# Four moves in the program order of a state-space stage: a logarithm, two row operations and a silu

**Profile.** One profiled execution on the slowest core, in us unless ns is written; L12 is line 12 of the kernel. 1 busy time (PEld: TensorE's weight loads), 2 busy tenths in 40 slices (PEclk: granted clock), 3 DMA queues, 4 the chain that ended last, 5 costly groups with the idle time before them and its releaser, 6 DMA issues. The chain is left out here.

```text
span 3877.6 us, 71418 instructions
## 1 busy us (share of the span) xinstructions
PE 3317.8 (86%) x25436; PEld 2329.2 (60%) x25505; DVE 2725.9 (70%) x4099; ACT 2214.4 (57%) x4247; POOL 2786.3 (72%) x1790
## 2 busy tenths in 40 slices
PE   3777877887887899999999999999999999547776
PEld 1333443443344677777777777777777777435553
DVE  4888888888895566766676667666766676785541
ACT  5778878887883455555555555555555555104443
POOL 3776777676674687877787788778887888107886
PEclk9999999999998899999999999999999999877887
DMA  3000000000100000000000000000000000103444
GB/s 123 28 28 33 27 27 25 35 27 22 38 28 1 17 7 2 7 7 7 4 4 7 7 4 4 7 7 7 2 7 7 7 1 7 36 1 65 88 82 71
DMA packets 75414, 88.47 MB, mean 23 GB/s; under 512 B 17696, under 2 KB 56224, under 8 KB 75040
## 3 DMA queue, kind: packets, MB, share of 16 engines
q1 hardware_dynamic: 56736, 69.82, 5.9%
q0 software_dynamic: 18432, 14.95, 2.7%
HBM read 68.23 MB, written 16.52 MB: 22 GB/s over the span
## 5 line engine op out<-in xcount | busy, mean ns | idle before, releaser
L1041 POOL TENSOR_SCALAR b_probs<-b_probs,b_inv 128x512 f32<-128x512 f32 x1024 | 1586.1, 1567 | 396.6 <-DVE b_inv L1198 394.9
L1077 ACT ACTIVATE b_probs<-b_s_ps,b_neg_max 128x512 f32<-128x512 f32 x1024 | 695.1, 693 | 682.1 <-DVE b_neg_max L1193 682.1
L341 POOL TENSOR_TENSOR choice_place<-a_h,a_c_row 128x1024 f32<-128x1024 f32 x256 | 546.0, 2138 | 255.2 <-DVE a_h L684 246.7
L1193 DVE TENSOR_REDUCE b_neg_max<-b_s_ps 128x2 f32<-128x1024 f32 x512 | 601.9, 1217 | 91.0 <-PE b_s_ps L1355 91.0
L684 DVE TENSOR_TENSOR_SCAN a_h<-key_home,a_drive 128x1024 f32<-128x1024 f32 x256 | 585.5, 2287 | 33.8 <-DVE a_drive L679 1.0
L780 PE MATMUL a_y_ps<-choice_place,a_ident_f 128*128 128x512 f32 x1024 | 523.6, 636 | 71.1 <-POOL choice_place L341 46.7
L1367 PE MATMUL b_pt_ps<-attention_ident,b_probs 128*128 128x128 f32 x4096 | 558.5, 279 | 9.8 <-POOL b_probs L1041 9.6
L1355 PE MATMUL b_s_ps<-b_k_t,b_q_t 64*128 64x256 f32 x4096 | 512.8, 390 | 20.7 <-issue 18.7
L1367 PEld LDWEIGHTS b_pt_ps<-attention_ident,b_probs 128*128 128x128 f32 x4096 | 438.4, 141 | 142.3 <-issue 108.1
L1379 PEld LDWEIGHTS b_o_ps<-b_probs_t,b_v 128*64 128x64 f32 x8192 | 443.5, 137 | 114.9 <-ACT b_probs_t L1084 72.8
L1379 PE MATMUL b_o_ps<-b_probs_t,b_v 128*64 128x128 f32 x8192 | 505.4, 276 | 0.0
(11 more groups left out here) (230 smaller groups left out, 4729.0 us busy)
## 6 DMA issues: line engine op xcount, KB each, us to landing
a_c_row<-a_c_rows SPq DMA_DIRECT2D x64, 512.0 KB, 3.8
c_w<-in_e_w SPq DMA_DIRECT2D x48, 256.0 KB, 2.6
out<-x_all SPq DMA_DIRECT2D x16, 256.0 KB, 2.3
token_rows<-b_xl SPq DMA_DIRECT2D x16, 256.0 KB, 2.3
c_w<-in_e_w SPq DMA_DIRECT2D x48, 64.0 KB, 2.7
token_rows<-x_all SPq DMA_DIRECT2D x1, 1536.0 KB, 11.3
c_xg<-token_rows,c_slot_token POOLq DMA_INDIRECT x96, 2.7
out<-c_yw,c_slot_token POOLq DMA_INDIRECT x96
```

What stands on the lines that cost most here:

```text
L341: pool.tensor_tensor(hc[:, n % 2, :, :], h[:, n % 4, :, :], c_row[:, n, :].unsqueeze(1).to_broadcast([P, 2, SEQ]), ALU.mult).then_inc(hc_m ...
L1041: pool.tensor_scalar(probs[:, g % 4, h, :], probs[:, g % 4, h, :], inv[:, g % 4, h:h + 1], None, ALU.mult).then_inc(evened, 1)
L1077: ins = act.activation(probs[:, g % 4, h, :], s_ps[:, g % 2, h, :], ACT.Exp, bias=neg_max[:, g % 2, h:h + 1], accum_out=sums[:, g % 2, h:h ...
L1193: dve.tensor_reduce(neg_max[:, g % 2, :], s_ps[:, g % 2, :, :], AX.X, ALU.max, negate=True).then_inc(maxed, 1)
```

**Starting point.**

| | us |
|---|---|
| median of 3 runs (lowest to highest) | 3881.71 (3879.24 to 3881.99) |
| the profiled execution | 3879.42 |
| span of the profile | 3877.6 |
| VectorE busy in 130 to 1040 us of the span (910 us) | 791.9 |
| ScalarE busy there | 744.8 |
| TensorE busy there | 723.4 |
| GpSimd busy there | 650.1 |

**Reference program.**

```python
x_conv = _silu(conv(x_in))
proj = x_conv @ x_proj_w.T                     # dt_raw (64), B (16), C (16)
delta = softplus(dt_raw @ dt_proj_w.T + dt_proj_b)
# per token t:
h = exp(delta_t * A) * h + (delta_t * u_t) * B_t
y_t = sum(h * C_t)
...
y = (y + x_conv * D_skip) * _silu(z)
x = x + y @ out_proj_w.T
# first expert layer: 8 experts, the best one for each token
xf = layernorm(x); idx = argmax(softmax(xf @ Wg + bg))
x = x + (gelu(xf @ W1[idx] + b1) @ W2[idx] + b2)
```

**Change tried.** The logarithm of sequence i+1 moves from slot 10, behind the first two gelus, to slot 9, right behind the exponential and the halved series. VectorE's `scan` is split into the driving product (`drives`) and the scan. The addition of the mixture moves from behind the scan of slot 1 to between the driving product and the scan of slot 2; the statistics of the mixed rows move from behind the scan of slot 3 to between the driving product and the scan of slot 4. In slot 6 the silu comes ahead of the choice.

```diff
                     if prep:
-                        soft_ln(i + 1) if n == 10 else None
                         if n == 5:
                             z_copy(i + 1)
                             sigmoid_x(i + 1)
...
                         if n == 9:
                             soft_exp(i + 1)
                             soft_half(i + 1)
+                            soft_ln(i + 1)
...
-            def scan(s, n, par):
+            def drives(s, n, par):
                 if n == 0:
                     dve.wait_ge(du_done, s + 1)
                 wait(dve, scanned, s * NST + n)
                 dve.wait_ge(b_made, s * NST + n + 1)
                 dve.tensor_tensor(drive[:, :, :], du[:, par, :, :], b_ps[:, :].unsqueeze(1).to_broadcast([P, 2, SEQ]),
                                   ALU.mult).then_inc(drove, 1)
+
+            def scan(s, n):
                 dve.wait_ge(decayed, s * NST + n + 1)
...
                 for n in range(NST):
-                    scan(i, n, par)
+                    drives(i, n, par)
+                    add_mixture(i - 2) if n == 2 and tail else None
+                    mix_stat(i - 1) if n == 4 and post else None
+                    scan(i, n)
...
                     if n == 1:
                         with_skip(i - 1) if post else None
-                        add_mixture(i - 2) if tail else None
-                    if n == 3 and post:
-                        mix_stat(i - 1)
                     if n == 6:
+                        silu(i + 1) if prep else None
                         choose(i - 1) if post else None
-                        silu(i + 1) if prep else None
```

**Outcome.** The kernel needs nearly the same time, 0.4% more.

| | before | after |
|---|---|---|
| median, us (lowest to highest, 6 runs each) | 3882.12 (3879.24 to 3884.04) | 3897.57 (3895.15 to 3900.01) |
| ratio after / before, 95% interval | | 1.004 (1.0027 to 1.0053) |
| span of the profile, us | 3877.6 | 3895.1 |
| start of the first scan to start of the last, us | 55.9 to 1216.4: 1160.5 | 55.75 to 1232.45: 1176.7 |
| TensorE's granted clock, whole span | 0.956 | 0.938 |

The kernel became slower by 15 us, and nearly all of it arose in the first stage: the stretch from the first scan to the last grew by 16.2 us, and the rest of the span by 1.3 us.

A forecast was written before the change was run, and what follows sets the result against it. VectorE was taken to set the first stage's pace. Some 60 us of filled gaps, over half given back at silu, choice and slot 12, left 25 us over 14 sequences: 3856 us, range 3834 to 3873.

The forecast's parts named there:

- the price of the wait for slot 12's row of B: First stage, TensorE: expert products wait in program order for late gelus ahead of this row; slot 12's product may wait about 1 us.
- ScalarE's 2.34 us: First two gelus on ScalarE start later by a table load and the logarithm, 1.28 + 1.06 us.
- The gaps to be filled: VectorE, first stage: driving products of slots 2 and 4 nearly all hide 14.8 us (mixture) and 22.6 us (statistics), 37.4 us.
- The logarithm's 25.5 us: VectorE's maximum waits for ScalarE's logarithm; ending about 2.6 us sooner, it removes most of these 25.5 us.
- What was expected back at silu and choice: VectorE arrives 2.5 us earlier, its inputs only about 1 us; gaps there grow by 1 to 1.5 us a sequence.
- The 16.6 us that were counted as a gap ahead of the silu: VectorE's idle time ahead of the silu over all sequences, listed among the gaps, some of it at the program's start.
- The slower side: Delayed gelus hold TensorE, and through it the drives, 3 us beyond the gaps' gain in 14 sequences: about 3898 us; chance 0.05.
- the 25 us of gain: First stage: some 1.8 us a sequence remain as net gain, over 14 sequences 25 us.

**Why the prediction was wrong.**

The prediction was 3856 us, faster by 26; measured were 3897.57 us, slower by 15.

**The main cause.** The logarithm, put ahead of the first two gelus on ScalarE, makes these gelus 2.37 us later. TensorE, which needs them for the expert layer, then idles for 4.12 to 4.51 us in a sequence instead of 1.30 to 2.40 us, and behind that the first expert's product takes 2.07 or 2.08 us instead of 1.16 us, in 14 sequences of 14: the granted clock has fallen from 1.00 to 0.50. From the start of that product to the end of the row of B for slot 12, which stands behind it in TensorE's order, it takes 4.63 to 4.65 us in 13 sequences and 3.93 us in one, instead of 2.45, and VectorE, which sets the pace, waits for that row. With 16 products by zero in TensorE's wait and all else as in the changed kernel, the clock stayed at 1.00, VectorE's wait in slot 12 fell from 3.52 to 1.31 us (from 48.5 to 18.5 us over the 14 sequences), and the first stage became 30.6 us shorter. So the logarithm's move has two effects. The gelus' lateness by itself eats up what the move gives: with the clock held by the zero products the stage took 1146.1 us from the first scan to the last, and with the logarithm put back and the other moves kept 1148.5 us (56.1 to 1204.6). The fall of the clock on top of it is the loss. Moved alone, the logarithm made the kernel 30 us slower (3914.89 us against 3884.55).

The fallen clock costs only where the row of B then comes too late for VectorE. With the logarithm put back, the clock fell in 8 of 14 sequences too, behind waits of 1.95 to 2.13 us, but the row of B was ready 1.42 to 1.90 us before VectorE wanted it, and no driving product of slot 12 waited. The changed kernel has lost that room: the row comes later, and VectorE, which no longer waits for the logarithm, comes sooner.

**The step that failed** is the price of the wait for slot 12's row of B, "that slot's product may wait about 1 us". The chain was the right one: late gelus, TensorE's expert products in program order, the row of B for slot 12. The prediction gives no sum for the 1 us; it names ScalarE's 2.34 us and leaves TensorE's speed out. Measured, slot 12's product waited 3.5 us a sequence (48.5 us in 14), and those of slots 13 to 15 another 1.1 us together (14.9 us). With the clock held it was 1.3 us in slot 12 and 0.6 us in the three behind it (18.5 and 8.9 us in 14). So for the lateness alone 1 us was near in slot 12 and left out the slots behind it; the clock, which the prediction doesn't have, more than doubled the whole. In the same stretches of the profiles, driving products waited 67.7 us for rows of B instead of 1.5. The trace of before had shown TensorE idle in front of the gelu for 1.30 to 2.40 us, and the expert's product at 2.08 us behind one of these waits; the prediction never asked what a longer wait does to TensorE itself. The Trainium skill, "TensorE: Matmul & The Clock Gate", section "HAM oscillation — how this bites in real kernels", tells of a kernel that waits for a DMA transfer between bursts of products and starts each burst at the lower clock, every time anew; this trace shows the same with ScalarE in the DMA's place, half the rate behind all 14 waits for the first gelu.

**In the slots behind, TensorE doesn't win the lost time back.** In slots with an expert its products follow one another without idle time and take 3.90 us, which is the spacing of the driving products at 857.08 and 860.98 us in the changed kernel; VectorE by itself takes 3.77 us (driving products at 832.14 and 835.91 us). So each later slot loses another 0.13 us. Issuing slot 12's row of B ahead of the late expert product therefore only moved the wait to slot 13 (3.96 us), and the kernel took 3897.21 us.

**The gaps to be filled.** Of the two that driving products were to fill, 37.4 us, the statistics' was (22.6 to 1.6 us). The mixture's was not, 14.8 to 10.9 us: TensorE was late for the last expert as well. That too comes from the logarithm's move, but not from the clock behind the first gelu: with the logarithm put back the mixture waited 0.9 us, with the zero products still 10.9 us. The logarithm's 25.5 us went, as forecast.

**What was expected back at silu and choice**, 1 to 1.5 us a sequence, was a little less: their idle time grew from 23.6 to 35.5 us, 11.9 us in 14 sequences or 0.85 us each. The 16.6 us that were counted as a gap ahead of the silu were a single wait at the program's start; no sequence had one there.

**The slower side** was named with the right road, gelus that hold TensorE, and 3898 us, but given a chance of 0.05. Its time comes out as the time before, less the 25 us of gain, plus 3 us in each of 14 sequences, so 4 us a sequence with the 1 us already counted; 4.5 us were measured in slots 12 to 15. It doesn't name the clock. The moves on VectorE alone gave 19 us in the medians (3865.57 against 3884.55 us) and 12.0 us in the profiled stage, of the 26 us of net gain that had been forecast for all four moves.

**What to carry to other kernels.**

When an operation is put ahead of what feeds TensorE, price not only its duration but TensorE's idle time in that place, and how long the result of TensorE's next products lies ready before it is wanted: here 3.1 us of such room were gone, 2.37 us of delay made VectorE wait 1.3 us in slot 12 with the clock held, and the products at half the clock made it 3.5 us. A wait removed from one engine (25.5 us for the logarithm) is worth nothing if the same reordering lengthens the wait of an engine that has no slack afterwards. Where such a wait can't be avoided, products that add zero in it can be a cheap remedy: 16 of them a sequence shortened this stage by 30.6 us.

**What the runs showed that was not expected.**

The length of the wait alone doesn't tell TensorE's clock. In the kernel before, waits of 2.39 us left it at 1.00 but once; behind the last of them, at 1129.83 us, the product took 2.08 us. With the logarithm put back and the other moves kept, waits of 1.95 to 2.13 us were followed by half the rate in 8 sequences, and others of 1.87 to 2.28 us by the full rate in 6. With the logarithm moved alone, four products behind 3.82 to 3.85 us of waiting started at the full rate. With slot 12's row of B issued early, half the rate was there in all 14 sequences behind waits of 2.77 to 3.31 us, in the one shown 3.00 us, that followed one of 0.94 us and a single product. VectorE's moves have made such a place as well: in 7 of the 14 sequences the changed kernel shows the row of B for slot 8 at 0.61 us instead of 0.38, behind a wait of 3.08 to 4.06 us for slot 7's product. No driving product of slot 8 waited for it. One of them (TensorE's timeline):

```profile
904.88 0.61 PE L775 MATMUL a_b_ps<-a_proj,a_pick_b 128*128 128x512 bf16 x1 [3.08 <-DVE a_drive L679]
```

The second surprise is the attention: 19.7 us of idle time in front of its score products, which no wait explains and which five kernels share, vanished in the kernel with 16 more products a sequence in the first stage's program. What sets it stays open.

ScalarE's table loads took 1.28 us wherever they stood, and the change left the number of loads in this place as it was, three. The Trainium skill, "ScalarE: Activation LUTs", section "What ACT_TABLE_LOAD costs", gives about 1283 ns for the load; the rows agree. It adds a drain of about 1380 ns to every switch, of which the rows show nothing: the logarithm starts at 844.85 us, 0.02 us behind the end of its load.
